# The low-rank step per batch: a selected matrix made by GpSimd and 64 float32 products in column tiles

## The diff under test

GpSimd now makes, for each chunk, the matrix of each of the 16 batches (ASEL, 128x16x32) from the five labels' matrices: one product of a label's matrix with a 0/1 row, then for each further label a product and a sum, 9 operations of 128x512 float32 for each chunk and 36 in all, each waiting for the one before. From the ninth split on, one such operation follows each split in GpSimd's program order. The low-rank step is 64 float32 products: 32 token columns as the held operand, 32 columns of the batch's matrix as the moving one, four batches in the four column tiles of the array. The high/low split of the labels' matrices, the 0/1 rows and VectorE's mask and sum at the end go away. The labels' matrices are loaded one head earlier.

```diff
-            for j in range(2, KV): ... if j == 3:   # load of LA and bias
+            ... if j == 2:
+            def select(step):
+
+                c, at = divmod(step, 2 * NLAB - 1)
+                l, adds = (at + 1) // 2, at > 0 and at % 2 == 0
+                if step > 0:
+                    pool.wait_ge(s["sel_turn"], step)
+                if adds:
+                    ins = pool.tensor_tensor(ASEL[:, c, :, :], ASEL[:, c, :, :], APART[:, :, :], ALU.add)
+                else:
+                    ins = pool.tensor_tensor(ASEL[:, c, :, :] if l == 0 else APART[:, :, :],
+                                             LA[:, c, l * R:(l + 1) * R].unsqueeze(1).to_broadcast([P, B, R]),
+                                             onehot[:, l, :].unsqueeze(2).to_broadcast([P, B, R]), ALU.mult)
+                ins.then_inc(s["sel_turn"], 1)
...
             for n, pair in enumerate(SPLITS):
                 pool.wait_ge(s["w_scaled"], n + 1)
                 pool.tensor_tensor(part(pair, 1), raw(pair), part(pair, 0), ALU.subtract).then_inc(s["w_lo"], 1)
-
+                if n == SELECT_FROM:
+                    pool.wait_ge(s["label_in"], 16)
+                    for l in range(NLAB):
+                        pool.tensor_scalar(onehot[:, l, :], label[:, :], float(l), None, ALU.is_equal).then_inc(s["onehot_ready"], 1)
+                    pool.wait_ge(s["onehot_ready"], NLAB)
+                    pool.wait_ge(s["la_in"], 16)
+                if n >= SELECT_FROM and selected < SELECT:
+                    select(selected)
+                    selected += 1
...
-            act.wait_ge(s["low_full"], NT)
-            act.activation(LOWS[:, :, :, :], LOWF[:, :, :].unsqueeze(2).to_broadcast([P, NT, NJ, R]),
-                           ACT.Copy).then_inc(s["low_copied"], 1)
+            act.wait_ge(s["low_done"], 1)
+            act.activation(LOWS[:, :, :, :], low_part[:, 0:NT * R].rearrange("p (n r) -> p n r", n=NT).unsqueeze(2)
+                           .to_broadcast([P, NT, NJ, R]), ACT.Copy).then_inc(s["low_copied"], 1)
...
-            for n in range(NT):
-                dve.wait_ge(s["low_done"], n + 1)
-                dve.tensor_tensor(LOWM[:, n, :, :, :],
-                                  pL[n][:, 0:2 * NLAB * R].rearrange("p (h l r) -> p h l r", h=2, l=NLAB),
-                                  onehot[:, n, :].unsqueeze(1).unsqueeze(3).to_broadcast([P, 2, NLAB, R]),
-                                  ALU.mult).then_inc(s["low_sel"], 1)
-                dve.wait_ge(s["low_sel"], n + 1)
-                dve.tensor_reduce(LOWF[:, n, :], LOWM[:, n, :, :, :].rearrange("p h l r -> p r (h l)"), AX.X, ALU.add
-                                  ).then_inc(s["low_full"], 1)
...
-            def low_rank(n, ic):
-                mm(pL[n][:, 0:2 * NLAB * R], XHL[:, 0, ic, n * P:(n + 1) * P],
-                   LAHL[:, ic, :, :].rearrange("p h l -> p (h l)"), start=(ic == 0), stop=False)
-                return mm(pL[n][:, 0:NLAB * R], XHL[:, 1, ic, n * P:(n + 1) * P], LAHL[:, ic, 0, :],
-                          start=False, stop=(ic == NC - 1))
+            def low_rank():
+                pe.wait_ge(s["sel_turn"], NC * (2 * NLAB - 1))
+                pe.wait_ge(s["x2_done"], KV * NC)
+                for n in range(NT):
+                    for ic in range(NC):
+                        for j in range(TB):
+                            b = n * TB + j
+                            last = mm(low_part[j * S:(j + 1) * S, n * R:(n + 1) * R], X2[:, ic, b * S:(b + 1) * S],
+                                      ASEL[:, ic, b, :], start=(ic == 0), stop=(ic == NC - 1))
+                last.then_inc(s["low_done"], 1)
...
-            pe.wait_ge(s["la_lo"], 1)
-            pe.wait_ge(s["x_lo"], NC)
-            for n in range(NT):
-                for ic in range(NC):
-                    last = low_rank(n, ic)
-                last.then_inc(s["low_done"], 1)
+            low_rank()
+            pe.wait_ge(s["x_lo"], 3)
             for oc in range(NC):
                 feed_forward(2, oc)
```

More of the change, by code:

```diff
@@ L50, in build_program @@
     w_cond = ext("w_cond", [P, NQ * S])
-    label_rows = ext("label_rows", [P, NT], i32)
+    label_rows = ext("label_rows", [P, B], i32)
     lora_a = ext("lora_a", [P, NC, NLAB * R])
@@ L91, in build_program @@
         xrow = sb("xrow", [P, NT])
-        label = sb("label", [P, NT], i32)
-        onehot = sb("onehot", [P, NT, NLAB])
+        label = sb("label", [P, B], i32)
+        onehot = sb("onehot", [P, NLAB, B])
         bias = sb("bias", [P, NC])
@@ L98, in build_program @@
         LA = sb("LA", [P, NC, NLAB * R])
-        LAHL = sb("LAHL", [P, NC, 2, NLAB * R], f32r)
+        ASEL = sb("ASEL", [P, NC, B, R])
+        APART = sb("APART", [P, B, R])
         BST = sb("BST", [P, E], f32r)
-        LOWM = sb("LOWM", [P, NT, 2, NLAB, R])
-        LOWF = sb("LOWF", [P, NT, R])
         LOWS = sb("LOWS", [P, NT, NJ, R])
@@ L157, in build_program @@
         pY = [pS, *pA, pT]
-        pL = [*pP, *pD]
+        low_part, low_turned = pP[1], pP[0]
         names = """num_in wcond_in fsc_in label_in la_in bias_in xt_in out_done
@@ L166, in build_program @@
             s_turned p_norm a_done a_hi a_lo d_done x2_done
-            la_hi la_lo onehot_ready
-            x_hi x_lo xb_ready low_done low_sel low_full low_copied low_t lowt_hi lowt_lo
+            onehot_ready sel_turn
+            x_hi x_lo xb_ready low_done low_copied low_t lowt_hi lowt_lo
             y_done ot_ready""".split()
@@ L285, in _ @@
                     load_dense(j - 1, k)
-                if j == 3:
+                if j == 2:
                     sp.dma_start(LA[:, :, :], lora_a).then_inc(s["la_in"], 16)
@@ L325, in _ @@
             pool.tensor_scalar(mask[:, :], mask[:, :], MASKED, None, ALU.mult).then_inc(s["mask_ready"], 1)
+            def select(step):
[10 more added lines that the diff above has]
+                ins.then_inc(s["sel_turn"], 1)
+            SELECT = NC * (2 * NLAB - 1)
+            SELECT_FROM = 8
+            selected = 0
             pool.wait_ge(s["v0_scaled"], 1)
@@ L331, in _ @@
                 pool.tensor_tensor(part(pair, 1), raw(pair), part(pair, 0), ALU.subtract).then_inc(s["w_lo"], 1)
+                if n == SELECT_FROM:
[7 more added lines that the diff above has]
+                    selected += 1
+            for step in range(selected, SELECT):
+                select(step)
+            pool.wait_ge(s["sel_turn"], SELECT)
             pool.wait_ge(s["bias_in"], 16)
@@ L475, in _ @@
                 projected("fold", c)
-                if c == 1:
-                    act.wait_ge(s["la_in"], 16)
-                    act.activation(LAHL[:, :, 0, :], LA[:, :, :], ACT.Copy).then_inc(s["la_hi"], 1)
             for c in range(NC):
@@ L481, in _ @@
                 act.activation(XHL[:, 0, c, :], X2[:, c, :], ACT.Copy).then_inc(s["x_hi"], 1)
-            act.wait_ge(s["low_full"], NT)
-            act.activation(LOWS[:, :, :, :], LOWF[:, :, :].unsqueeze(2).to_broadcast([P, NT, NJ, R]),
-                           ACT.Copy).then_inc(s["low_copied"], 1)
+            act.wait_ge(s["low_done"], 1)
+            act.activation(LOWS[:, :, :, :], low_part[:, 0:NT * R].rearrange("p (n r) -> p n r", n=NT).unsqueeze(2)
+                           .to_broadcast([P, NT, NJ, R]), ACT.Copy).then_inc(s["low_copied"], 1)
             act.wait_ge(s["low_t"], 1)
-            act.activation(LOWT[:, :], pL[0][:, :], ACT.Copy).then_inc(s["lowt_hi"], 1)
+            act.activation(LOWT[:, :], low_turned[:, :], ACT.Copy).then_inc(s["lowt_hi"], 1)
         @block.vector
@@ L765, in _ @@
             attended(KV - 1)
-            dve.wait_ge(s["label_in"], 16)
-            for l in range(NLAB):
-                dve.tensor_scalar(onehot[:, :, l], label[:, :], float(l), None, ALU.is_equal).then_inc(s["onehot_ready"], 1)
             for c in range(1, NC + 1):
                 projected("fold", c)
[L771 to L774, removed]
             end = KV - 1
@@ L784, in _ @@
                               ).then_inc(s["x_lo"], 1)
-            dve.wait_ge(s["onehot_ready"], NLAB)
-            for n in range(NT):
-                dve.wait_ge(s["low_done"], n + 1)
-                dve.tensor_tensor(LOWM[:, n, :, :, :],
-                                  pL[n][:, 0:2 * NLAB * R].rearrange("p (h l r) -> p h l r", h=2, l=NLAB),
-                                  onehot[:, n, :].unsqueeze(1).unsqueeze(3).to_broadcast([P, 2, NLAB, R]),
-                                  ALU.mult).then_inc(s["low_sel"], 1)
-                dve.wait_ge(s["low_sel"], n + 1)
-                dve.tensor_reduce(LOWF[:, n, :], LOWM[:, n, :, :, :].rearrange("p h l r -> p r (h l)"), AX.X, ALU.add
-                                  ).then_inc(s["low_full"], 1)
             dve.wait_ge(s["lowt_hi"], 1)
-            dve.tensor_tensor(LOWT[2 * R:P, :], pL[0][2 * R:P, :], LOWT[2 * R:P, :].bitcast(f32), ALU.subtract
```

(8 more changed lines are left out.)

## What the kernel has to compute

```python
x = x + attn(cond(x, weights, itok_B_0_15), w_qkv, w_dense)   # 8 key heads, 32 query heads
# second half, on the new x (128 batches, 32 tokens, 512 wide)
base = einsum('bsi,oi->bso', x, W)
low = einsum('bsi,bir->bsr', x, lora_A[label])     # lora_A (5, 512, 32)
delta = einsum('bsr,or->bso', low, lora_B_w) * (16 / 32)
h = base + delta
w = scale * (qweight - zero_point)
x = x + einsum('bsi,oi->bso', h, w) + bias
```

## The kernel as it stood

| what | value |
|---|---|
| time, median of 3 runs | 284.91 us (283.65 to 285.71) |
| profiled execution, its span, on the slowest of 8 cores | 282.7 us (all cores 279.6 to 282.7) |
| TensorE matmul busy | 270.0 us, 96% |
| VectorE busy | 211.6 us, 75% |
| ScalarE busy | 157.1 us, 56% |
| GpSimd busy | 102.0 us, 36% |
| GpSimd busy from 40 to 80 us | 14.04 of 40 us |
| GpSimd busy from 200 to 240 us | 24.10 of 40 us |
| TensorE's share of the chain that ended last | 70% |
| mean granted TensorE clock on that core | 0.996 of full |

### Profiler output for the unedited kernel

One profiled execution on the slowest core, in us unless ns is written; L12 is line 12 of the kernel. 1 busy time (PEld: TensorE's weight loads), 2 busy tenths in 40 slices (PEclk: granted clock), 3 DMA queues, 4 the chain that ended last, 5 costly groups with the idle time before them and its releaser, 6 DMA issues.

```text
span 282.7 us, 5597 instructions; the slowest of 8 cores (279.6 to 282.7 us)
## 1 busy us (share of the span) xinstructions
PE 270.0 (96%) x2332; PEld 148.4 (52%) x2332; DVE 211.6 (75%) x369; ACT 157.1 (56%) x204; POOL 102.0 (36%) x63
## 2 busy tenths in 40 slices
PE   7888999999999999999999999999999999999992
PEld 2665443744444645464546454645564644445881
DVE  2596979899778787868786878788879685643553
ACT  2056657647845484638473847394648799421010
POOL 4012361408233523442344334433443588016200
PEclk9999999999999999999999999999999999999998
DMA  6998741234340714070407040004650000000006
GB/s 131 293 340 289 243 148 60 77 121 122 104 148 2 177 48 150 2 216 9 152 2 219 3 151 0 2 0 116 223 151 0 2 2 0 0 2 0 0 0 148
DMA packets 8520, 27.24 MB, mean 96 GB/s; under 512 B 1456, under 2 KB 1840, under 8 KB 8368
## 3 DMA queue, kind: packets, MB, share of 16 engines
q1 hardware_dynamic: 8208, 26.30, 30.7%
q10 hardware_dynamic: 288, 0.59, 0.8%
HBM read 25.84 MB, written 1.05 MB: 95 GB/s over the span
## 4 chain that ended last, share of the span: by engine, by line
PE 70%; DVE 17%; ACT 4%; DMA 4%; issue 2%; POOL 1%; SPq 0%; DVEq 0%; ACTq 0%
PE pP L881 26%; PE pD L944 23%; PE pP L868 6%; PE pP L904 5%; DMA RQ<-w_heads 4%; DVE BM L498 3%; PE pA L1012 2%; DVE QHL L504 2%; PE pS L916 2%; PE pS L932 2%; DVE AHL L567 2%; ACT WQ L375 1%; ACT RQ L377 1%; DVE X L574 1%; PE pS L1012 1%
## 5 line engine op out<-in xcount | busy, mean ns | idle before, releaser
L881 PE MATMUL pP<-CHL,WQ 128*128 128x512 f16 x468 | 105.0, 379 | 1.9 <-DVE WQ L504 1.0
L944 PE MATMUL pD<-AHL,WD 128*128 128x512 f16 x384 | 85.7, 379 | 0.5 <-issue 0.5
L331 POOL TENSOR_TENSOR WQ<-RQ,WQ 128x1024 f16<-128x1024 f32 (+1 forms) x27 | 56.4, 2098 | 62.8 <-ACT RQ L377 62.7
L881 PEld LDWEIGHTS pP<-CHL,WQ 128*128 128x128 f16 x468 | 44.7, 99 | 53.3 <-issue 1.6
L944 PEld LDWEIGHTS pD<-AHL,WD 128*128 128x128 f16 x384 | 36.8, 99 | 43.4 <-issue 1.2
L331 POOL TENSOR_TENSOR WD<-RD,WD 128x1024 f16<-128x1024 f32 x16 | 34.0, 2130 | 67.5 <-ACT RD L377 67.5
L375 ACT ACTIVATE WQ<-RQ,SC 128x1024 f16<-128x1024 f32 (+1 forms) x27 | 30.3, 1124 | 9.3 <-DVE SC L528 9.3
L498 DVE TENSOR_REDUCE BM<-RQ 128x1 f32<-128x1024 f32 (+1 forms) x29 | 34.4, 1194 | 1.2 <-DMA RQ<-w_heads 0.9
L504 DVE SCALAR_TENSOR_TENSOR QHL<-pP,QHL 128x512 f16<-128x512 f32 x32 | 22.0, 689 | 14.5 <-ACT QHL L392 14.1
L574 DVE SCALAR_TENSOR_TENSOR X<-pD,undo,X 128x512 f32<-128x512 f32 x32 | 23.6, 737 | 10.1 <-PE pD L944 10.1
L377 ACT ACTIVATE RQ<-RQ,SC 128x1024 f32<-128x1024 f32 (+1 forms) x27 | 30.2, 1119 | 0.0
(11 more groups left out here) (128 smaller groups left out, 298.1 us busy)
## 6 DMA issues: line engine op xcount, KB each, us to landing
RQ<-w_heads SPq DMA_DIRECT2D x24, 512.0 KB, 4.3
RD<-w_dense SPq DMA_DIRECT2D x16, 512.0 KB, 3.4
X<-x_cols SPq DMA_DIRECT2D x1, 1024.0 KB, 18.3
RQ<-w_base SPq DMA_DIRECT2D x2, 512.0 KB, 7.2
RQ<-q_ffn SPq DMA_DIRECT2D x2, 512.0 KB, 3.9
out<-XN SPq DMA_DIRECT2D x3, 256.0 KB, 3.7
XN<-x_rows ACTq DMA_DIRECT2D x1, 512.0 KB, 8.1
XN<-x_rows SPq DMA_DIRECT2D x1, 512.0 KB, 7.7
```

What stands on the lines that cost most here:

```text
L331: pool.tensor_tensor(part(pair, 1), raw(pair), part(pair, 0), ALU.subtract).then_inc(s["w_lo"], 1)
L881: last = mm(pP[number(i, t) % 2][:, :], head_piece(i, t, w, c), CHL[:, h, c, :], start=(c == 0 and w + h == 0), stop=(c == NC - 1 and w == 1))
L944: last = mm(pD[c % 2][:, :], WD[i % 2][:, w, c, g * P:(g + 1) * P], AHL[:, h, g, :], start=(g == 0 and w + h == 0), stop=(g == G - 1 and w ...
```

## Forecast, written ahead of the run

TensorE, almost never idle, was taken to set the end. From 284.91 us, less 2.1 for the low-rank step, plus 3.4 for the delay at the fold, came 286.2 us, range 283.4 to 289.2.

## Measured

Slower: a run takes 0.52% more time than it did.

The changed kernel takes 286.47 us, median of 15 runs, against 284.78 us before: the ratio is 1.0052 with a 95% interval of 1.0036 to 1.0068. It is slower by half a per cent, inside the 1% band. Runs disturbed by a fallen clock on a whole die are left out of the ratio.

A forecast was written before the change was run, and what follows sets the result against it.

The forecast's parts named there:

- low-rank step on TensorE: Low-rank step at the end: the new form was to take 2.0 us instead of 4.14, saving about 2.1 us.
- wait at the fold: Fold: TensorE was to start late, waiting for GpSimd's last feed-forward split behind four selections; 3.4 us taken.
- late work of VectorE before the fold: VectorE ahead of the fold: the prediction put no delay there.
- clock after the wait: TensorE after the wait at the fold: the prediction had no cost for a falling clock.
- What bounds the kernel: Whole run: TensorE, almost never idle, sets the end; a change counts by what it takes from or adds there.
- The gain: Low-rank step: 128 records at 2.0 us, judged from early mixing-weight products, against 4.14 us; saves about 2.1 us.
- The place of the cost: GpSimd ahead of the fold: the cost in one place, four selections before the last feed-forward split; 3.4 us.
- The price of a selection: GpSimd ahead of the fold: 1.3 us taken for each selection, with 1.17 and 1.94 us as the alternatives.
- the sum by the lower price: Fold: at 1.17 us for each of four selections, its split ends at 238.7 us, some 2.9 us late.
- the way to a kernel slower by over 1%: Fold: selections with two broadcast operands cost 1.94 us, delay 6.0 us, kernel 288.8 us; chance of over 1% slower 0.30.
- The step that failed: GpSimd away from the fold: idle more than half of the time over most of the run, so 36 selections fit.
- The term that was not there: TensorE at the fold: the prediction counted the delay only, with nothing for a fall of the clock.

## Looking back

### Why the prediction came true, and where its terms were off

The main cause of the measured outcome is the order of GpSimd's work ahead of the fold, the products that multiply the base and feed-forward matrices together. Four selections of 1.05 to 1.28 us stand between the splits that the fold waits for, and TensorE, which is otherwise full, stands still for 2.72 us there instead of 0.19. With only these four moved behind the splits the kernel took 282.6 us, 2.0 us less than the kernel before in the same call; with them in place it took 286.47 us.

The sum, term by term:

| term | predicted | measured | how |
|---|---|---|---|
| low-rank step on TensorE | -2.1 us | -2.92 us | 4.14 to 1.22 us in the two traces (the old step 4.14 to 4.20 by core) |
| wait at the fold | +3.4 us | +2.53 us | 2.72 against 0.19 us |
| late work of VectorE before the fold | none | +0.93 us | the fold came 3.46 us later on each core, less 2.53; 0.80 of it shown to be VectorE held by GpSimd |
| clock after the wait | none | about +1.0 us | +1.69 us with the wait, +0.67 with it filled |
| sum | +1.3 us | +1.5 us | the medians: +1.69 us |

- **What bounds the kernel.** It was said that TensorE sets the end and a change counts by what it adds to TensorE's row. That was so: from the first scores product of head 0 to the end of the low-rank step a core whose clock held needed 232.36 us against 231.75, 0.61 us more, and the three terms of its row make 2.53 + 0.93 - 2.92 = 0.54; the other 0.07 us came between the fold and the low-rank step (29.84 us instead of 29.77). The kernel with its wait filled by unused products, in whose trace no core's clock fell at the fold, took 0.67 us more than the kernel before.
- **The gain.** The direction was right and the size too small. The estimate took 15 ns for a record from the products that pick the mixing weights at the kernel's start; here a record takes 9.5 ns. The early stretch was a poor model: just before it five products of 128x512 float16 took 2.31 us, 0.46 us each, where the same shape took 0.23 us in the fold. So TensorE probably ran at the lower of its two clock levels there; that is argued from these durations and not shown, for the profile's clock row has 1.00 for that stretch.
- **The place of the cost.** Right: the one long wait, at the fold, for four selections and not for 36. It was read from GpSimd's timeline, where the burst ahead of the fold had 1.8 us of gaps, not from its 36% of busy time.
- **The price of a selection.** It was put at 1.3 us, between 1.17 and 1.94. It was 1.05 for a product and 1.27 for a sum, 1.16 on the mean, so the sum by the lower price (2.9 us of delay) was the better one. The measured delay is shorter still, 2.53 us: each record reaches some 0.05 us into the next, so the four selections took 4.47 us from start to start, not 4 x 1.17 = 4.68, and the splits between them were shorter in the same way. A selection of 1.94 us, the way to a kernel slower by over 1%, did not come.
- **The step that failed.** The sum put nothing for the selections away from the fold, since GpSimd is idle there for more than half of the time. The last head came 0.93 us later, by another way: a two-column operation of VectorE that meets a selection waits for its end. With the four selections moved and one more, the one that met VectorE's scale operation of the last head, that operation took 0.17 us instead of 0.97 and the fold came another 0.80 us earlier on every core. The rest, 0.93 - 0.80 = 0.13 us, was not traced further (0.15 us with the five moved); a held operation just before the last head (1.07 us) may be behind it.
- **The term that was not there.** TensorE's 2.7 us without work let the clock fall on two of eight cores, and 12 products took 4.45 us instead of 2.76. Over the 12 runs in the ratio it was the rule: 63 of 96 cores had a mean granted clock of 0.994 or below, and in all 12 the slowest core was one of them. With 11 unused products in the wait no core's clock fell at the fold in the trace, only 9 of 80 cores were at 0.994 or below over ten runs, and the kernel took 285.3 us. How much of the time the clock explains is known only roughly, for the intervals of the two ratios, 1.0036 to 1.0068 and 0.9998 to 1.0058, overlap.

So the predicted 286.2 us lies 0.3 us from the measured 286.47 partly by luck. The gain was put 0.8 us too small and the wait 0.9 us too long, together 1.7 us too high; two costs of together 1.9 us, one of them an estimate, were not in the sum at all.

### What to carry to other kernels

An engine that is idle for half of the run is not free at every place: before work is added to it, look for the burst that another engine waits for, and put the new work behind it. Here 32 of 36 operations could stay and four had to move, by one condition in a loop, to turn +1.7 us into -2.0; moving a fifth took another 0.80 us off TensorE's row. Where a wait on the busiest engine can't be avoided, its price can be more than its length, because the clock may fall behind it. And a price read from the first microseconds of a run need not hold later: here it was 15 ns for a record against 9.5.

### What the runs showed of the hardware

- **GpSimd holds short VectorE operations, by their form.** On core 5 of the changed kernel six operations of 128x2 int32 began while a selection ran and took 0.85 to 1.07 us, each until the selection's end; alone they take 0.17. One-column operations (128x1) at 97.55 and 153.62 us began during selections too and took 0.15. In the kernel that kept the old low-rank step and had the selections added, one of 128x4 took 1.24 us instead of 0.16. The Trainium skill, "SBUF — State Buffer", section "Who interferes with whom", has it that GpSimd shares a pair of ports with VectorE, that the lock is exclusive, and that whoever comes second "fully blocks" until the first instruction ends; and "VectorE: DVE Perf Modes", section "What auto-detection actually checks", that an operation takes the mode with two ports if it has a single source, source and destination lie in SBUF, and their outermost sizes above one are both even or equal. The traces agree for the two-column operations, held at 0.97 us and free at 0.17, and for the one-column ones, which were not held.
- **A standstill of 2.7 us can lower TensorE's clock, but need not.** It fell on two cores of eight in the traced execution of the changed kernel, on five of eight in the kernel that kept the old step and had the selections added, and on none with the wait filled by products or gone. Over all the runs in the ratios, 63 of 96 cores of the changed kernel had a mean granted clock of 0.994 or below and 9 of 80 with the wait filled. The Trainium skill, "TensorE: Matmul & The Clock Gate", section "What's actually happening", says that "the default state is throttled, and activity releases the throttle"; the run with unused products in the wait agrees, with 12 products in 2.76 us where they had taken 4.45.
- **Float32 products of 32 by 32 in four column tiles are cheap.** 64 products make 128 records and take 1.22 us, where 16 pairs of float32r products of 320 and 160 columns took 4.14.
- **A GpSimd operation of 128x512 float32** takes 1.05 us as a product with two broadcast operands and 1.27 us as a sum in place, so the form with the broadcasts was the cheaper one here (the same operation without them was not run); the float32 addition of the bias with one tensor operand takes up to 1.94 us in the same kernel, which stayed unexplained.
